# The last group's softmax sums added on GpSimd instead of multiplied on TensorE, in a two-layer cross attention

## The diff under test

`TAIL` is the number of last groups whose probability tiles TensorE sums itself. It goes from 1 to 0. `N_ACC`, the POOL adds of a unit, goes from 8 to 10; in `total`, `parts` holds the two accumulators alone, so 16 records remain of 32. On POOL the adds of group 4 move from behind the spread of the queries (in the next unit's group 0) to group 4 itself, and the adds of group 5 take their place. ScalarE's exponential of group 1 waited for the sum of TensorE before it wrote over a tile of group 5; it now waits for POOL's add of that tile.

```diff
-TAIL = 1
+TAIL = 0
...
                             elif g == 0:
                                 act.wait_ge(s_acc, (u - 1) * N_ACC + acc_count(G - 2, h))
                             else:
-                                act.wait_ge(s_job, banks.done(("sum", u - 1)))
+                                act.wait_ge(s_acc, (u - 1) * N_ACC + acc_count(G - 1, h))
                         nc.scalar.activation(tile_of(n).rearrange("p j c -> p (j c)"), sc_ps[n % SC][0:TP, 0:W], ACT.Exp).then_inc(s_exp, 1)
```

## What the kernel has to compute

```python
# layer 0
Q = (x @ Wq.T + bq); K = (ctx @ Wk.T + bk); V = (ctx @ Wv.T + bv)        # split in 32 heads
scores = where(mask0, einsum('blhd,bvhd->bhlv', Q, K) / 4, -inf)
attn = softmax(scores, axis=-1)
x = layernorm(x + einsum('bhlv,bvhd->blhd', attn, V) @ Wo.T + bo) * ln_g + ln_b
# layer 1: keys and values are the context itself
z = layernorm(x) * gamma + beta
scores = where(mask1, einsum('bhsd,bhtd->bhst', split(z @ Wq1.T), split(ctx)) / 4, -inf)
out = x + einsum('bhst,bhtd->bhsd', softmax(scores), split(ctx)) @ Wout.T
```

## Baseline

| | before |
|---|---|
| median of 3 runs | 1618.05 us |
| the profiled execution | 1616.43 us, span 1614.6 us |
| mean granted TensorE clock | 0.963 of full speed |
| PE (TensorE) busy | 1531.3 us, 95%, 17920 matmul records |
| DVE (VectorE) busy | 905.5 us, 56% |
| POOL (GpSimd) busy | 680.8 us, 42%, 662 instructions |
| ACT (ScalarE) busy | 587.3 us, 36% |
| chain that ended last | PE 85%, DVE 8%, DMA 3%, issue 2%, POOL 1% |

### One profiled run, no edit

The page is one execution under the profiler, slowest core; times in us unless marked ns, Lnnn a source line. Parts: engine busy times, 40 slices in busy tenths (PEclk is TensorE's granted clock), DMA queues, the critical chain, the costliest instruction groups (busy, mean ns, idle before and its releaser), DMA issues.

```text
span 1614.6 us, 42314 instructions
## 1 busy us (share of the span) xinstructions
PE 1531.3 (95%) x17920; PEld 1157.8 (72%) x17920; DVE 905.5 (56%) x2276; ACT 587.3 (36%) x1194; POOL 680.8 (42%) x662
## 2 busy tenths in 40 slices
PE   6998899998999989998999989999899998999797
PEld 4776677776787667776778767776677776776665
DVE  4355335686267743677256762567535774466463
ACT  3233223442344323443234432444234442344133
POOL 1143134562356423564245622455225642346354
PEclk9998799999999999999999999999999999999699
DMA  8754231345214660355513553144601563022210
GB/s 301 280 186 140 103 135 59 111 155 204 91 59 147 213 224 8 116 159 174 201 52 115 170 171 143 60 138 159 212 7 60 169 206 139 19 80 72 86 46 24
DMA packets 117289, 209.64 MB, mean 130 GB/s; under 512 B 9725, under 2 KB 90493, under 8 KB 116509
## 3 DMA queue, kind: packets, MB, share of 16 engines
q1 hardware_dynamic: 116988, 206.60, 37.6%
q10 hardware_dynamic: 112, 0.34, 0.1%
HBM read 153.96 MB, written 76.57 MB: 143 GB/s over the span
## 4 chain that ended last, share of the span: by engine, by line
PE 85%; DVE 8%; DMA 3%; issue 2%; POOL 1%; ACT 0%; POOLq 0%; SPq 0%; ACTq 0%; DVEq 0%
PE sc_ps L740 21%; PE job_ps L663 17%; PE job_ps L676 16%; PE pv_ps L761 11%; PE max_ps L700 10%; PE job_ps L776 4%; PE job_ps L787 4%; DVE max_ps L974 3%; DVE xt_lo L961 2%; PE job_ps L804 2%; DVE norm L1076 1%; DMA max_keys<-mask_rows 1%; POOL rstd L1189 1%; DMA weights<-in_Wk0T_dram 1%; DMA weights<-in_Wv0T_dram 1%
## 5 line engine op out<-in xcount | busy, mean ns | idle before, releaser
L974 DVE CUSTOM_DVE_ANT_0 max_ps<-max_ps,bias_row 112x500 f32<-112x500 f32 x768 | 506.9, 701 | 366.0 <-PE max_ps L700 365.4
L930 ACT ACTIVATE probs<-sc_ps 125x448 f32<-125x448 f32 x768 | 381.2, 543 | 441.5 <-PE sc_ps L740 413.0
L1178 POOL TENSOR_TENSOR acc<-acc,probs 125x448 f32<-125x448 f32 x384 | 443.3, 1180 | 130.1 <-ACT probs L930 130.1
L1178 POOL TENSOR_TENSOR acc<-probs 125x448 f32<-125x448 f32 x128 | 146.8, 1169 | 429.4 <-ACT probs L930 429.4
L740 PE MATMUL sc_ps<-max_rows,max_keys 64*125 64x224 f32 x1536 | 235.2, 273 | 2.6 <-DVE max_rows L986 1.4
L761 PE MATMUL pv_ps<-probs,vals 125*32 125x112 f32 x6144 | 230.2, 268 | 0.5 <-ACT probs L930 0.5
L663 PE MATMUL job_ps<-xt_hi,wk_hi 128*128 128x500 f32 x384 | 166.8, 434 | 31.2 <-DVE xt_lo L961 31.2
L740 PEld LDWEIGHTS sc_ps<-max_rows,max_keys 64*125 64x125 f32 x1536 | 179.5, 189 | 8.6 <-DMA max_keys<-mask_rows 3.4
L870 ACT ACTIVATE key_hi<-job_ps,cols 128x500 fp32r<-128x500 f32 x96 | 65.3, 680 | 292.8 <-PE job_ps L663 211.7
L761 PEld LDWEIGHTS pv_ps<-probs,vals 125*32 125x32 f32 x6144 | 136.1, 110 | 45.3 <-issue 1.4
L676 PE MATMUL job_ps<-wv_hi,xt_hi 128*125 128x512 f32 x384 | 160.7, 418 | 3.5 <-DVE xt_lo L1050 1.3
(11 more groups left out here) (92 smaller groups left out, 2455.8 us busy)
## 6 DMA issues: line engine op xcount, KB each, us to landing
vals<-in_ctx_dram SPq DMA_DIRECT2D x32, 750.0 KB
context_turned<-in_ctxT_dram SPq DMA_DIRECT2D x7, 3000.0 KB, 18.4
mem_hi<-context_hi SPq DMA_DIRECT2D x28, 750.0 KB, 6.0
xt_lo<-context_turned SPq DMA_DIRECT2D x21, 1000.0 KB, 5.2
context_hi<-xt_hi SPq DMA_DIRECT2D x21, 1000.0 KB, 4.2
context_lo<-xt_lo SPq DMA_DIRECT2D x21, 1000.0 KB, 7.3
mem_lo<-context_lo SPq DMA_DIRECT2D x27, 750.0 KB, 4.5
wo<-in_Wo0T_dram SPq DMA_DIRECT2D x8, 1024.0 KB, 7.0
```

The costliest lines, as they stand in the source:

```text
L930: nc.scalar.activation(tile_of(n).rearrange("p j c -> p (j c)"), sc_ps[n % SC][0:TP, 0:W], ACT.Exp).then_inc(s_exp, 1)
L974: nc.vector.tensor_tensor_reduce(out=bank, in0=bank, in1=bias_row[:, layer, c * CW:(c + 1) * CW], scale=1.0, scalar=FLOOR, op0=ALU.add, op ...
L1178: nc.gpsimd.tensor_tensor(acc[0:TP, h, :], first, probs[0:TP, n % RING * W:(n % RING + 1) * W], ALU.add).then_inc(s_acc, 1)
```

## Forecast, written ahead of the run

TensorE was taken to set the pace, with 85% of the chain of waits. A gain of 29 us less 12 us of costs left about 17 us, so 1601 us, 8 times in 10 between 1590 and 1612.

## Measured

New time over old: 0.9968, so close to no change.

The kernel after took 1609.48 us, the median of 6 runs (1608.66 to 1611.0). Six runs of the kernel before, taken beside them and earlier, have their median at 1615.63 us. The ratio is 0.9968, with a 95% interval of 0.9956 to 0.9979: the change is worth about 6 us (3.4 to 7.1 by the interval), where 17 were forecast. The profiled execution took 1609.83 us with a span of 1607.9 us, at a mean granted clock of 0.964.

The account below looks back on a forecast made before the run.

Parts of the forecast that it names:

- The removed half is worth 0.45 us a unit, 29 us for 64 units.: In TensorE's sum: leaving out half its 32 records gains about 0.45 us a unit, 29 us for 64 units.
- POOL stays ahead of the sum in the steady unit, by 0.6 us.: In the steady unit: POOL's adds, two more than before, end at 702.4, 0.6 us ahead of the sum at 703.04.
- The rival: In most units POOL falls behind; TensorE waits some 0.9 us in each of 64, 58 us back, about 1645 us; slower: 0.07.
- At the end 1.7 us are added.: At the kernel's end nothing hides POOL's last adds: 2.2 us more, less the half sum, plus 1.7 us.
- 3 us for early units, 7 us for VectorE beside a busier POOL.: Costs allowed: 3 us for early units without a key job in the last group, 7 us for VectorE, on the chain in places.

## Looking back

### Why the prediction was partly right: the direction held, the worth of the removed half did not

The main cause of the outcome: the half of TensorE's sum that went had stood in front of a wait that had not shown yet. The change made the kernel faster by 5 to 6 us of 1615 because the removed records gave 13.5 us, not 29, and POOL's added work cost 8. The measured 1609.48 us lies inside the stated range of 1590 to 1612 us, but not because the sum was right: a gain of 0.3% is the outcome "within 0.5%", which had a chance of 0.13 against 0.80 for a larger gain. That it lies inside is luck in part: the costs, put too high as well, took back some of the gain put too high.

- **"The removed half is worth 0.45 us a unit, 29 us for 64 units."** (A unit is one of the 64 pieces in which the kernel does its work.) This is the step that failed: the whole half was taken as gain, and the wait behind it was put at nothing. With the 16 records left out and no POOL add in their place the kernel was only 13.5 us faster. Two things make up the difference. The distance from the start of the sum to TensorE's next instruction shrinks by 0.38 us (from 0.90 to 0.52 us where a job follows the sum), not by 0.45; that would be 24 us for 64 units. And in 53 units the next instructions are the scores of group 1, which need the bank that ScalarE's exponential of the unit's first tile is still reading. The exponential starts when the last pass of the scores ends, 0.10 us after the start of the sum, and takes 0.54 us; the 32 records took 0.90 us and covered it, the 16 do not. In 49 units the distance only fell to 0.70 us, so 0.18 us of the 0.38 was given back, some 9 us. 24 less 9 is 15, near the 13.5 us measured (11.3 to 17.3 by the interval). With a round of maxima moved from ahead of the scores' last pass to between it and the shorter sum, the steady unit went from 18.03 to 17.86 us and the kernel to 1603.18 us; the same move in the kernel with the 32 records gave nothing (1614.37 against 1614.46 us).
- **How the profile could have said it.** The trace of the kernel before had the numbers: the exponential started at 703.14, 0.10 us behind the sum at 703.04, and two of them took 0.98 us. A half sum ends near 703.45 and the first exponential near 703.68. The code says that the scores of group 1 wait for it. The list of waits had only 1.5 us in 4 places for this wait, all in the last unit, because the other work hid it; a wait that does not show has a margin, and the margin is what a removal has to be measured against.
- **The Trainium skill, "Perfetto Trace Analysis", section "Matmuls",** advises to rotate independent groups of matmuls through different PSUM banks so that one bank is read while the next is written. The trace agrees as far as it goes: three banks take the two tiles of each group in turn, and the wait comes just where the second tile of group 1 returns to the first bank.
- **"POOL stays ahead of the sum in the steady unit, by 0.6 us."** Right, with a margin of 0.86 us (adds end at 698.32, sum at 699.18). The sum waits for POOL in two places, 4.5 us together against 2.4 us before. The rival, that POOL falls behind in each unit and the kernel ends near 1645 us, did not come about.
- **"At the end 1.7 us are added."** Right in kind: POOL's two last adds stand bare there. With 32 records kept and POOL's adds added, the last unit grew from 11.66 to 13.82 us, 2.2 us, because TensorE's wait for POOL grew from 0.80 to 2.96 us. In the kernel after the last sum took 0.62 us in place of 1.01, which leaves 1.8 us.
- **"3 us for early units, 7 us for VectorE beside a busier POOL."** The whole bill of POOL's work was put at 12 us with the end, and measured 8.2 us: the kernel with both the 32 records and POOL's adds took 1622.62 us. In the early units 0.5 us of it is found in the one unit whose sum waits for POOL, where 3 were allowed for all of them. VectorE's part was right in kind, and 7 us was somewhat too much: in the units in which it splits the next batch's context, four splits took 4.65 us beside POOL's added work and 4.08 without it, and the unit 19.72 us in place of 19.00 in the mean of five. Six such units make 3 to 4 us; 1 to 3 us of the 8.2 are not placed.
- **The Trainium skill, "SBUF — State Buffer", section "Who interferes with whom",** says that a VectorE instruction with two inputs in SBUF contends with a GpSimd instruction that reads SBUF, while one with at most one SBUF input, outside its two-port modes, does not. (SBUF is the memory that the engines work from.) The trace agrees on both: the splits read two SBUF tensors and grew, while the maxima, whose other input is in PSUM, took 701 ns in the mean before and after, all 768 of them.

The sum, redone with what was measured: 13.5 less 8.2 is 5.3 us. The predicted 17 was 29 less 12. The costs were put too high by 4 us and the gain too high by 15. The two runs behind it have intervals of some 3 us to either side, so the single terms are known less well than the 6 us of the whole.

### What to carry to other kernels

Before a piece of work is priced at its own length, look at what the instruction behind it waits for, and at when each of those is ready. Work on the busiest engine that runs while another engine prepares what comes next is worth, when it is removed, only the part that exceeds the other engine's step, even where the list of waits shows nothing. If such work must go, move other independent work into its place: here one line of order, free of cost, gave back as much again as the change had gained.

### What the runs showed of the hardware

VectorE's split of a 128x500 tile, with two inputs in SBUF, took between 0.67 and 1.61 us in one and the same kernel, by what POOL did beside it: in the kernel before, 29 splits with POOL idle took 0.67 us and 36 with POOL busy throughout took 0.95 to 1.59. The median of 84 went from 0.954 to 1.052 us when POOL's adds went from 512 to 640. POOL's adds stayed near 1.15 us in the median (1.12 to 1.63). TensorE's granted clock fell to the lower level (1.2 GHz) at different moments in different executions. In the kernel after, TensorE was busy for 0.13 us of the 1.80 us from 1458.20, and in the 1.90 us from 1459.90 the mean granted clock was 0.56 of full speed: 12 score records took 1.53 us. The kernel before had a like pause in that unit, and its clock stayed at 1.00 and the records at 0.84 us; the unit took 17.56 us before and 18.88 after. That scatter is as large as most single effects told of here, so effects were read from units of the same kind that repeat over the batches.
